# A gated cross-attention block with routed experts, rebuilt: batch-wide attention steps, half-width values, a separate output product, packed expert numbers

## The chip, the cores and the metric

One core of one Trainium2 chip. The metric is the device time of the program in microseconds, median of three executions.

## The reference

```python
x = x + tanh(g_xattn) * attention(layernorm(x), ctx, ctx, Wq, Wk, Wv, Wo, bo)
x = x + tanh(g_ffn) * experts(layernorm(x), router_w, w_gate, w_up, w_down)

# attention: 16 heads of 64, softmax(q k^T / 8) v, then out @ Wo.T + bo
# experts: logits = xt @ router_w.T; the two largest are kept, g = sigmoid of them over their sum
#   out += g_e * ((silu(xt @ w_gate[e]) * (xt @ w_up[e])) @ w_down[e])
```

x and ctx are 32 batches of 128 tokens with 128 features, all float32. There are 8 experts with a hidden width of 256, so 4096 tokens give 8192 pairs of token and expert.

## The kernel before

The kernel has two stages, attention with the router, and the expert tiles. Each engine has a program of its own, written out by hand, and executes it strictly in that order; semaphores tie the programs together.

**Attention.** Two batches make a unit, two units a loop body. A half batch (eight heads) makes a step: `STEPS = 8` per body, 64 in all. The order within a step on TensorE is: scores of the next eight heads; fills of slot A; eight transpositions of the normalized probabilities (`transposes`, L938); fills of slot B; the value products (`values`, L950, 16 float32 instructions for eight heads); fills of slot C. A fill is a piece of other work that goes through the two PSUM banks `pj` in turn: XT transposes the unit's x and context (L869, L872); QK is a quarter of a Q or K projection; V a quarter of a batch's values; X2T transposes the normalized rows for the router (L889), LG computes the logits (L891), RK the ranks within each expert (L896, L898). `fills_at` says which fill stands in which step. A projection is a product of float32 values split into a high and a low part, three products in a row (`product`, L854 to L856).

Wv and Wo are folded in the prologue: for each head the 64x128 pieces are multiplied (`value_weights`, L847), so a head's values are 128 wide, a batch has four V fills and a unit eight, and the value products of all 16 heads add up to the attention output in one bank (`oa` or `ob`).

ScalarE computes the exponentials (L707, one for each head, with its sum), copies the transposed probabilities to SBUF (L715), and some of the fills (L693, L696), and x2T (L698). VectorE finds each head's maximum (L1258), normalizes (L1264, L1266, one multiplication of 128x512 for four heads), copies the other fills (L1181, L1178), adds the output to x (L1207), takes the second norm's statistics (L1210, L1212) and writes `rows` (L1116), and chooses experts (L1125 to L1151). GpSimd computes both inverse roots (L518 to L523, six dependent instructions for a batch or a unit), counts, adds the bias to x (L568), and scatters the rows of a unit to their expert's region in DRAM (L601, four indirect transfers in a row per unit, in the unit's last step, and behind them the next root). The queue of SyncE loads x and context for the unit after next.

**Tiles.** Rows lie sorted by expert, in one region for units 0 to 13 and one for the last two. VectorE plans (`count_tiles`, `find_experts`, `find_first_rows`) which 128 rows make a tile and of which expert: 64 + 16 = 80 tiles, some of them spare. For each tile SyncE loads the rows (ring of 8), TensorE transposes them (L1026), multiplies by gate and up weights (L854 to L856), transposes the product of ScalarE's silu and VectorE (L1043) and multiplies by the down weights (L1051); VectorE scales, GpSimd scatters the result to DRAM (L650). The weights of a tile are addressed by a register: at the start of each loop body of eight tiles TensorE's queue reads ten expert numbers from `expert_of`:

```python
experts = load_values(expert_of[0:1, bass.ds(it * RING, BEHIND + RING)], mybir.EngineType.PE, E - 1)
```

At the end the two results of each token are loaded back in eight groups of four batches (`y12`), each group by two transfers whose pieces are rows of 512 bytes, added to x (L1377, L1380) and stored (L817).

**Prologue.** SyncE's queue loads x, context, Wq, Wk, Wo and Wv as whole tensors, then the experts' weights. Every weight is transposed by TensorE (L838) and split into its high and low part by ScalarE and VectorE.

Of the kernel before, what the change touches and what calls it, by code (L numbers as in the profile page):

```python
# [5 lines left out]
F32 = mybir.dt.float32  # L6
F32R = mybir.dt.float32r
U32 = mybir.dt.uint32
# [14 lines left out]

UB = 2
# [3 lines left out]
STEPS = BB * OB  # L28
# [3 lines left out]

# [12 lines left out]
TB = sum(NTB)  # L48
SPARE = E
# [8 lines left out]
BESIDE = 3  # L58
assert UNITS[0] * UB % GT == 0 and max(SOON, BESIDE) < RING
PLAN_STEPS = 13  # L60
CONSTS = 19
LATE_AT = 5

def fills_at(j, first, last):  # L70


    q, bb, even = j % (UB * OB), j // OB, j % OB == 0
    slots = {"A": [], "B": [], "C": []}
    if not even and not (first and bb < 1):
        slots["A"].append(("X2T", 0, bb - 1))
    if not even and not (first and bb < 1):
        slots["B"].append(("LG", 0, bb - 1))

    due = {  # L80
        0: {"A": [("V", 1)], "B": [("V", 2), ("V", 3)], "C": [("V", 4), ("V", 5)]},
        1: {"A": [("V", 6)], "B": [("V", 7)]},
        2: {}, 3: {},
    }[q]
    ahead = {
        0: {},
        1: {"B": [("XT", 0)], "C": [("QK", 0)]},
        2: {"A": [("QK", 1)], "B": [("QK", 2), ("QK", 3)], "C": [("QK", 4)]},
        3: {"A": [("QK", 5)], "B": [("QK", 6), ("QK", 7)], "C": [("V", 0)]},
    }[q]  # L90
    for s, parts in due.items():
        slots[s] += [(name, part, None) for name, part in parts]
    if q == 3 and not (first and j < 4):
        slots["C"].append(("RK", 0, j // 4 - 1))
    if last and j == UB * OB:
        slots["B"].append(("CT", 0, 0))
    if not (last and j >= UB * OB):
        for s, parts in ahead.items():
            slots[s] += [(name, part, None) for name, part in parts]
    return slots  # L100


def fills_of(first, last):
# [3 lines left out]


PROLOGUE = [(name, part) for name, parts in
            [("WQ", 2), ("XT", 1), ("QK", 8), ("RW", 1), ("V", 1)] for part in range(parts)]  # L110
AHEAD = len(PROLOGUE)
# [4 lines left out]
BASE = AHEAD + N_FIRST - N_MID  # L116
# [3 lines left out]
class Fill:  # L120

# [11 lines left out]

# [3 lines left out]

class Body:  # L140


    def __init__(self, it, first=False, last=False, second=False):
        self.it, self.first, self.last, self.second = it, first, last, second
        self.plan = fills_of(first, last)

    def slot(self, j, s):

        return [(name, part, bb, self.fill(self.plan.index((j, s, n))))
                for n, (name, part, bb) in enumerate(fills_at(j, self.first, self.last)[s])]  # L150

    def fill(self, at):
        return Fill(AHEAD + at) if self.first else Fill(BASE + at, self.it)

    def find(self, name, part, steps):

        for j in steps:
            kind = (False, False) if j < 0 else (self.first, self.last)
            for s, parts in fills_at(j % STEPS, *kind).items():
                for n, entry in enumerate(parts):  # L160
                    if entry[:2] == (name, part):
                        at = fills_of(*kind).index((j % STEPS, s, n))
                        return Fill(BASE - N_MID + at, self.it) if j < 0 else self.fill(at)

    def ahead(self, name, part, us):

        if us == 0 and self.first and not (name == "V" and part > 0):
            return prologue_fill(name, part)
        late = name == "V" and part > 0
        return self.find(name, part, range(4 * us, 4 * us + 2) if late else range(4 * us - 3, 4 * us))  # L170
# [1288 lines left out]
```

## Time and profile before

| what | value |
|---|---|
| three executions | 710.11, 707.94, 708.74 us, median 708.74 |
| profiled execution: span, which is all that the profile gives of its time | 708.5 us |
| TensorE busy | 625.4 us (88%) |
| VectorE busy | 509.8 us (72%) |
| ScalarE busy | 399.0 us (56%) |
| GpSimd busy | 277.4 us (39%) |
| mean granted clock of TensorE | 0.967 |
| bytes moved by DMA | 33.25 MB, mean 47 GB/s |

The span is the time from the first to the last instruction. The busy time of an engine is the union of its instructions; where a group's line gives a sum, it can overlap with another group's of the same engine, since instructions are pipelined. So in a timeline the distance from start to start says what one instruction costs, and its duration is longer. A float32 product is recorded as two instructions.

### The profile page before, as it was taken

What the parts mean: (1) busy time and instruction counts of PE and PEld (TensorE: products, weight loads), DVE (VectorE), ACT (ScalarE), POOL (GpSimd) and SP (SyncE); (2) the same over time, 40 slices, a digit from 0 to 9 for tenths busy, and PEclk for the clock granted to TensorE, in tenths of its full rate; (3) what the DMA queues carried; (4) which work ended last, traced back from release to release, by engine and by line L of the source; (5) the groups of instructions that cost most, each with busy time, mean ns of one, the idle gap of its engine ahead of it and who ended that gap; (6) DMA issues with size and microseconds to landing.
All of it is one profiled execution on the core that took longest, in us unless ns stands there. A gap on an engine that the chain in (4) does not pass through costs nothing.

```text
span 708.5 us, 17379 instructions
## 1 busy us (share of the span) xinstructions
PE 625.4 (88%) x4803; PEld 545.3 (77%) x4804; DVE 509.8 (72%) x1479; ACT 399.0 (56%) x1553; POOL 277.4 (39%) x565
## 2 busy tenths in 40 slices
PE   3899989998989898988989898989897898998981
PEld 3688969797878787887979696878786787777871
DVE  4787868686868686776867786868587565765556
ACT  2476746565556665555656565555565456555550
POOL 4751242424242434333332424242323464556753
PEclk9999999999999999999999999999999899999997
DMA  8300000000000000000000000100001232244387
GB/s 238 108 17 1 17 16 17 17 16 30 0 30 0 30 10 20 15 15 15 15 15 15 15 15 24 36 15 0 16 5 43 66 86 66 83 112 106 87 240 207
DMA packets 48472, 33.25 MB, mean 47 GB/s; under 512 B 5416, under 2 KB 45488, under 8 KB 48432
## 3 DMA queue, kind: packets, MB, share of 16 engines
q1 hardware_dynamic: 39152, 21.10, 11.2%
q0 software_dynamic: 4608, 9.51, 4.0%
q10 hardware_dynamic: 4672, 2.17, 1.1%
q8 instruction: 18, 0.29, 0.2%
q14 instruction: 22, 0.18, 0.1%
HBM read 19.03 MB, written 13.73 MB: 46 GB/s over the span
## 4 chain that ended last, share of the span: by engine, by line
PE 46%; DVE 21%; issue 14%; POOL 11%; DMA 3%; ACT 3%; DVEq 1%; POOLq 1%; SPq 1%; ACTq 0%
PE ob L950 7%; POOL sorted_rows L601 7%; PE pj L854 6%; PE pj L856 4%; PE pj L855 4%; PE pj L1051 4%; PE sa L927 3%; DVE p_buf L1266 2%; PE tb L938 2%; PE ta L938 2%; DVE qkT L1181 2%; DVE neg_maxb L1258 2%; DVE x_all L1207 2%; DVE xcT_lo L1184 1%; PE ta L1026 1%
## 5 line engine op out<-in xcount | busy, mean ns | idle before, releaser
L707 ACT ACTIVATE p_buf<-sa,neg_maxa 128x128 f32<-128x128 f32 x256 | 90.7, 366 | 78.1 <-DVE neg_maxa L1258 75.8
L601 POOL DMA_INDIRECT sorted_rows<-rows,slot x64 | 66.6, 1041 | 166.5 <-DVE rows L1151 128.9
L650 POOL DMA_INDIRECT results<-y,places x80 | 78.0, 975 | 51.6 <-issue 27.9
L707 ACT ACTIVATE p_buf<-sb,neg_maxb 128x128 f32<-128x128 f32 x256 | 93.0, 405 | 0.0
L927 PEld LDWEIGHTS sa<-qkT 64*128 64x128 f32 x512 | 62.5, 189 | 17.0 <-issue 11.2
L927 PE MATMUL sa<-qkT 64*128 64x128 f32 x512 | 74.8, 287 | 0.8 <-DVE qkT L1181 0.8
L927 PE MATMUL sb<-qkT 64*128 64x128 f32 x512 | 74.8, 287 | 0.0
L1181 DVE COPY v<-pj 128x512 f32<-128x512 f32 x80 | 54.6, 687 | 23.3 <-PE pj L856 22.6
L854 PE MATMUL pj<-wvo_hi,xcT_lo 128*128 128x512 f32 x128 | 63.5, 496 | 6.9 <-DVE v L1181 4.5
L518 POOL TENSOR_SCALAR ve<-mv 128x1 f32<-128x1 f32 (+1 forms) x48 | 12.6, 262 | 145.4 <-DVE mv L1212 106.9
L950 PE MATMUL ob<-v,pT_buf 128*128 128x128 f32 x512 | 65.0, 281 | 3.1 <-ACT pT_buf L715 3.0
L950 PEld LDWEIGHTS ob<-v,pT_buf 128*128 128x128 f32 x512 | 61.1, 195 | 5.2 <-issue 3.9
L950 PEld LDWEIGHTS oa<-v,pT_buf 128*128 128x128 f32 x512 | 59.8, 192 | 5.6 <-issue 5.5
L950 PE MATMUL oa<-v,pT_buf 128*128 128x128 f32 x512 | 63.7, 277 | 0.1
L927 PEld LDWEIGHTS sb<-qkT 64*128 64x128 f32 x512 | 62.5, 189 | 0.0
L707 ACT ACTIVATION_READ_ACCUMULATOR p_buf<-sb,neg_maxb 128x1 f32 x256 | 62.2, 243 | 0.0
L696 ACT COPY v<-pj 128x512 f32<-128x512 f32 x48 | 28.1, 586 | 50.8 <-PE pj L856 49.1
L856 PE MATMUL pj<-wvo_hi,xcT_hi 128*128 128x512 f32 x128 | 52.7, 412 | 0.0
L855 PE MATMUL pj<-wvo_lo,xcT_hi 128*128 128x512 f32 x128 | 52.6, 411 | 0.0
L707 ACT ACTIVATION_READ_ACCUMULATOR p_buf<-sa,neg_maxa 128x1 f32 x256 | 52.0, 203 | 0.0
L1266 DVE TENSOR_TENSOR p_buf<-p_buf,rdena 128x512 f32<-128x512 f32 x64 | 49.8, 778 | 2.2
L1116 DVE TENSOR_SCALAR rows<-x_all,mv,rs 128x128 f32 (+1 forms) x64 | 19.2, 344 | 44.4 <-POOL rs L523 44.4
(204 smaller groups left out, 1803.4 us busy)
## 6 DMA issues: line engine op xcount, KB each, us to landing
xt<-sorted_rows SPq DMA_DIRECT2D x80, 65.0 KB, 1.9
qkT<-results SPq DMA_DIRECT2D x16, 256.0 KB, 4.4
x_in<-in_x SPq DMA_DIRECT2D x16, 128.0 KB, 2.2
c_in<-in_ctx SPq DMA_DIRECT2D x16, 128.0 KB, 2.3
out<-qkT ACTq DMA_DIRECT2D x8, 256.0 KB, 2.6
results<-y,places POOLq DMA_INDIRECT x80, 2.3
sorted_rows<-pad_rows SPq DMA_DIRECT2D x2, 520.0 KB
sorted_rows<-pad_rows SPq DMA_DIRECT2D x16, 65.0 KB
```

Source lines behind the costliest of these rows:

```text
L601: nc.gpsimd.indirect_dma_start(sorted_rows[n], bass.IndirectOffsetOnAxis(slot[:, us, b, k:k + 1], axis=0), rows[:, us * UB + b, k, :], Non ...
L650: nc.gpsimd.indirect_dma_start(results, bass.IndirectOffsetOnAxis(places[:, r:r + 1], axis=0), y[:, r, :], None)\
L707: op = nc.scalar.activation(p_buf[:, c, par, i * P:(i + 1) * P], s_ps[c][:, i * P:(i + 1) * P], ACT.Exp, bias=neg_max[c][:, i:i + 1], scal ...
L854: nc.tensor.matmul(outp, ll, rh, start=True, stop=False)
L855: nc.tensor.matmul(outp, lh, rl, start=False, stop=False)
L856: return nc.tensor.matmul(outp, lh, rh, start=False, stop=True)
L927: mm = nc.tensor.matmul(s_ps[c][:, i * P:(i + 1) * P], q[rows, 4 * o + i, tok], k[rows, 4 * o + i, tok], start=True, stop=True)
L938: mm = nc.tensor.transpose(t_ps[c][:, i * P:(i + 1) * P], p_buf[:, c, par, i * P:(i + 1) * P], ident[:, :])
L950: mm = nc.tensor.matmul(o_ps[slot][:, 0:P], pT_buf[:, c, par, i * P:(i + 1) * P], v[:, slot, 8 * o + 4 * c + i, :], start=o == 0 and c == ...
L1051: mm = nc.tensor.matmul(y_ps[r % 2][:, 0:P], hidT[:, r % 2, c * P:(c + 1) * P], wd_flat[:, bass.ds(e * (FC * P) + c * P, P)], start=c == 0 ...
L1181: nc.vector.tensor_copy(projected(name, part, us), fill_ps[f.bank][:, :]).then_inc(pj_moved[f.bank], 1)
L1266: nc.vector.tensor_tensor(p, p, rden[c][:, :].unsqueeze(2).to_broadcast([P, 4, P]), ALU.mult)\
```

## The change

**Attention.** A step is now a batch, `STEPS = 4` per body, 32 in all, and scores run two batches ahead (`AHEAD = 2`). The four score banks hold a whole batch, two banks `m_ps` hold in turn the transposed probabilities, the values and the output. TensorE's step in full:

```diff
+                    for o in range(OB):
+                        for c in range(2):
+                            if (o, c) == (0, 1) and not early:
+                                if not (bd.first and j == 1):
+                                    logits(n - 2, bd.find("X2", 0, j - 1))
+                                pe.wait_ge(out_moved, n)
+                            turn_probs(n, j, o, c)
+                            run("ABCD"[2 * o + c])
+                    run("E")
+                    if not (bd.last and k >= STEPS):
+                        for o in range(OB):
+                            scores(n + AHEAD, k, o, [bd.qk(4 * o + i, k // UB) for i in range(4)])
+                    for o in range(OB):
+                        values(n, j, o, [bd.values(OB * (j % UB) + o, j // UB)])
+                    run("F")
+                    run("G")
+                    output(n)
+                    for name, part, ref, f in bd.slot(j, "H"):
```

Slots A to D hold one Q or K fill each, E the transposition of a unit's inputs or the ranks, F and G one value fill each, H the transposition of `rows` of the batch before. A unit has four value fills. The value products of two heads go to the two column halves of the array, and the output is a product of its own with Wo:

```diff
+                for i in range(4):
+                    for c in range(2):
+                        at = (2 * i + c) * HD
+                        mm = nc.tensor.matmul(m_ps[1 - o][c * HD:(c + 1) * HD, i * P:(i + 1) * P],
+                                              v[:, j // UB % BU, j % UB, o, at:at + HD],
+                                              pT_buf[:, o, c, i * P:(i + 1) * P], start=True, stop=True)
+                mm.then_inc(pv_done, 1)
...
+                pe.wait_ge(oT_ready, OB * (b + 1))
+                for o in range(OB):
+                    for i in range(4):
+                        mm = nc.tensor.matmul(m_ps[0][:, 0:P], oT[:, o, i * P:(i + 1) * P], woT[:, 4 * o + i, :],
+                                              start=o == 0 and i == 0, stop=o == OB - 1 and i == 3)
```

ScalarE copies the values (`move_values`, two for each batch) and the even Q, K and V fills; its exponentials are spread between the copies, 11 of a batch's 16 in the step two before it and 5 in the step before it (`HELD = 11`):

```diff
+                    move_turned(n, 0, 0, early)
+                    run("A")
+                    exp_next(0, 1)
+                    move_turned(n, 0, 1, early)
+                    run("B")
+                    exp_next(1, 2)
+                    move_turned(n, 1, 0, early)
+                    run("C")
+                    exp_next(2, 3)
+                    move_turned(n, 1, 1, early)
+                    run("D")
+                    exp_next(3, 16 - HELD)
+                    run("E")
+                    exp_new(0, 2)
+                    move_values(n, 0)
+                    exp_new(2, 4)
+                    move_values(n, 1)
+                    run("F")
+                    exp_new(4, 6)
...
+                    run("G")
+                    exp_new(6, 16 if bd.last and j == 1 else HELD)
+                    if not (early or bd.last and j == STEPS - 1):
+                        move_x2(bd.find("X2", 0, j))
```

VectorE copies the odd fills. It normalizes a batch one step ahead, three multiplications of four; GpSimd does the fourth at the end of its step (`normalize_last`), and scatters one batch (two transfers) in each step, with the root of the second norm ahead of them:

```diff
+                    if q == 1 and not (bd.first and us == 0):
+                        count_unit(bd.unit(us - 1), (us + 1) % BU)
+                    if not (bd.first and j == 0):
+                        root_x2(bd.batch(j - 1))
+                    if q == 1 and not (bd.last or bd.ending and us == 1):
+                        root_x(bd.unit(us + 3))
+                    if q == 0 and not bd.first:
+                        address_unit(bd.unit(us - 2), us, None if bd.second else 16 * K * (bd.it - 1))
...
+                        scatter_batch(us, q)
+                    if q == 1 and not bd.last:
+                        residual(bd.unit(us + 2), us, 16 * bd.it + 32)
+                    if not (bd.last and j + 1 >= STEPS):
+                        normalize_last(bd.batch(j) + 1, j + 1)
```

**Prologue.** Wq and Wk are loaded in halves, each with its own semaphore, x and context of the first unit by ScalarE's queue; the product of Wv and Wo is gone. TensorE does some dummy products (`keep_busy`: 6, 9, 3) between the first transpositions. Before the first step it has done Q, K and V of unit 0, half of Q and K of unit 1, and the scores of two batches:

```diff
+PROLOGUE = [("XT", 0, 0)] + [("QK", k, 0) for k in range(8)] + [("V", 0, 0), ("V", 1, 0), ("XT", 0, 1), ("RW", 0, 0),
+            ("V", 2, 0), ("V", 3, 0)] + [("QK", k, 1) for k in range(4)]
```

**Tiles.** One tile fewer in each region, `TILES = [t - 1 for t in NT]`, 63 + 15 = 78. Eight expert numbers are packed into one word of three bits each; TensorE's program is written out for all tiles in place of a loop, reads a word once for eight tiles, two tiles ahead, and takes each number out by a shift and a mask:

```diff
+                return (words[w] >> (3 * digit)) & (E - 1)
...
+                gate_up(t, expert(t))
+                ahead = word_of(t + SOON)[0] if t + SOON < N_TILES else 0
+                if ahead not in words:
+                    if ahead == NTB[0]:
+                        pe.wait_ge(plan, 2 * PLAN_STEPS)
+                    load_word(ahead)
```

The 15 late tiles have a buffer of their own and are loaded at once. VectorE's planning for the late region is cut into pieces that stand in different tiles. Results are laid out so that a token's eight rows of a group are contiguous, 4 KB for each partition; a group is one transfer, and seven of the eight are issued from ScalarE's queue during the last tiles:

```diff
+        by_token = results[0:K * TOKENS].rearrange("(g p n) d -> g p (n d)", g=NG, p=P)
+            eng.dma_start(y12[:, g, :, :].rearrange("p k d -> p (k d)"), by_token[g]).then_inc(y12_loaded[g], 16)
```

## Rows read from the trace of the kernel before

**Rows 1.** Busy time by stretch, whole core; columns: engine busy us (instructions), granted clock, DMA share.
```profile
260.00:320.00 60.00, 54.39 (x435) 47.48 (x434) 45.20 (x123) 35.44 (x146) 22.43 (x56) 0.97 0.06 18
```

**Rows 2.** Timeline of TensorE in attention; columns: start us, duration us, operation, [idle before].
```profile
302.74 0.30 PE L889 MATMUL pj<-ident,rows 128*128 128x128 f32 x1 [1.81 <-DVE rows L1116]
...
336.56 0.33 PE L889 MATMUL pj<-ident,rows 128*128 128x128 f32 x1 [2.27 <-DVE rows L1116]
...
338.10 1.06 PE L938 MATMUL tb<-ident,p_buf 128*128 128x128 f32 x4
```

**Rows 3.** Waits, whole span: who waited for whom, us in total, times, longest.
```profile
PE pj L889 <- DVE rows L1116: 28.9, 14, 2.5
```

**Rows 4.** Timeline of TensorE, 319 to 345 us.
```profile
319.66 0.60 PE L938 MATMUL ta<-ident,p_buf 128*128 128x128 f32 x4
...
320.54 0.29 PE L891 MATMUL pj<-rwT,x2T 128*128 128x8 f32 x2
320.70 0.39 PE L854 MATMUL pj<-xcT_hi,wq_lo 128*128 128x256 f32 x1
...
321.50 0.28 PE L854 MATMUL pj<-xcT_hi,wk_lo 128*128 128x256 f32 x1
...
322.19 1.95 PE L950 MATMUL ob<-v,pT_buf 128*128 128x128 f32 x16
323.97 0.29 PE L896 MATMUL pj<-count,before 128*128 128x16 f32 x2
...
331.56 0.48 PE L854 MATMUL pj<-wvo_hi,xcT_lo 128*128 128x512 f32 x1
...
332.34 0.39 PE L854 MATMUL pj<-wvo_hi,xcT_lo 128*128 128x512 f32 x1
...
343.87 0.37 PE L927 MATMUL sa<-qkT 64*128 64x128 f32 x1
343.88 0.37 PE L927 MATMUL sb<-qkT 64*128 64x128 f32 x1
...
344.96 0.38 PE L854 MATMUL pj<-xcT_hi,wk_lo 128*128 128x256 f32 x1
```

**Rows 5.** Timeline of ScalarE, 319 to 322 us.
```profile
319.48 0.37 ACT L707 ACTIVATE p_buf<-sa,neg_maxa 128x128 f32<-128x128 f32 x1
...
320.87 0.60 ACT L715 COPY pT_buf<-ta 128x512 f32<-128x512 f32 x1
321.34 0.62 ACT L715 COPY pT_buf<-tb 128x512 f32<-128x512 f32 x1
```

**Rows 6.** VectorE: a group by form (busy us, mean ns), then one line of its timeline.
```profile
L1266 DVE TENSOR_TENSOR p_buf<-p_buf,rdenb 128x512 f32<-128x512 f32 x64 | 44.8, 701 | 2.2
...
316.35 1.04 DVE L1266 TENSOR_TENSOR p_buf<-p_buf,rdena 128x512 f32<-128x512 f32 x1
```

**Rows 7.** GpSimd: a group by form, then one line of its timeline.
```profile
L615 POOL TENSOR_TENSOR wgu_lo<-x_all,wgu_hi 128x512 fp32r<-128x512 f32 x8 | 10.9, 1358 | 0.6
...
316.11 0.73 POOL L568 TENSOR_TENSOR x_all<-x_in,bo_t 128x256 f32 x1
```

**Rows 8.** Tile stage: instructions on xt (durations, first and last start), then TensorE's timeline.
```profile
L1026 PE MATMUL ta<-ident,xt x80: 272/273/448, 555.0 to 689.3; 128*128 128x128 f32 x80
...
611.73 0.32 PE L1026 MATMUL ta<-ident,xt 128*128 128x128 f32 x1 [1.08 <-issue]
...
614.88 0.27 PE L1026 MATMUL ta<-ident,xt 128*128 128x128 f32 x1
...
616.36 0.27 PE L1026 MATMUL ta<-ident,xt 128*128 128x128 f32 x1
```

**Rows 9.** Timeline of TensorE in the prologue.
```profile
9.47 1.94 PE L838 MATMUL pj<-ident,p_buf 128*128 128x128 f32 x8 [9.47 <-DMA p_buf<-in_L_xattn_Wq]
...
15.88 0.36 PE L854 MATMUL pj<-xcT_hi,wq_lo 128*128 128x256 f32 x1 [0.85 <-issue]
```

**Rows 10.** Timeline of TensorE at the end.
```profile
694.14 1.42 PE L1051 MATMUL pj<-wd,hidT 128*128 x8
```

More of the change, by code:

```diff
@@ L155, in find @@
[L155 to L170, printed above, removed]
@@ L742, in body, with exp_next @@
-                    more = not (bd.last and j == STEPS - 1)
+                    n = bd.batch(j)
+                    us, q = divmod(j, UB)
                     def run(s):
-                        for name, part, _, f in bd.slot(j, s):
-                            move(name, part, f, bd.unit_of(name, part, j), s)
+                        for name, part, ref, f in bd.slot(j, s):
+                            move(name, part, f, ref)
+                    def exp_next(a, b):
+                        if not (bd.last and j + AHEAD >= STEPS):
+                            exps(n + 1, j + 1, range(HELD + a, HELD + b), bd.first and j == 0)
@@ L970, in _ @@
+            pe.wait_ge(w_moved, 6)
+            fill("V", 0, 0, prologue_fill("V", 0), None)
+            scores(0, 0, 1, [prologue_fill("QK", k) for k in range(4, 8)], early=True)
+            fill("V", 1, 0, prologue_fill("V", 1), None)
+            fill("XT", 0, 1, prologue_fill("XT", 0, 1), None)
+            turn_weights(3)
             f = prologue_fill("RW", 0)
@@ L998, in body @@
-                    run("A")
-                    transposes(n, j % 2, first=bd.first and j == 0)
-                    run("B")
-                    bb, o = divmod(j, OB)
-                    values(n, bd.batch(bb), bb % UB, o, j % 2,
-                           [bd.ahead("V", 4 * (bb % UB) + 2 * o + h, j // 4) for h in range(2)], early=bd.first and bb < UB)
-                    run("C")
+                    n = bd.batch(j)
+                    k = j + AHEAD
+                    early = bd.first and j == 0
@@ new lines, in normalize_next @@
+                    def normalize_next(o):
+                        if not (bd.last and j + 1 >= STEPS):
+                            normalize(n + 1, j + 1, o)
+                    ends = bd.last and j + AHEAD >= STEPS
+                    if first:
+                        stats_x(2, 0, 32)
+                    else:
+                        add_attention(bd.batch(j - 1))
+                    if not first:
+                        stats_x2(bd.batch(j - 1))
+                    if ends:
+                        normalize_next(0)
@@ new lines, in body @@
+                    run("B")
+                    if q == 1 and not (bd.last or bd.ending and us == 1):
+                        stats_x(bd.unit(us + 3), (us + 1) % BU, 16 * ((us + 3) // 2 + 1) + 16 * bd.it)
+                    if q == 0 and not bd.first and not (bd.last and j == 2):
+                        gate_unit(bd.unit(us - 2), us)
+                    if first:
+                        norm_x(2, 0)
+                    run("D")
+                    if not ends:
+                        for c in range(2):
+                            find_max(n + AHEAD, 0, c)
@@ new lines, in body @@
+                    run("E")
+                    if not ends:
+                        for c in range(2):
+                            find_max(n + AHEAD, 1, c)
+                    if bd.last and j == 3:
+                        find_first_rows(0)
+                    if not first:
+                        norm_x2(bd.batch(j - 1), (j - 1) % BB, None if bd.first or (bd.second and j == 0) else
+                                16 * K * (bd.it + (-1 if j == 0 else 0)))
+                    if not ends:
+                        normalize_next(0)
```

1030 lines of the change are left out of this document (558 added, 472 removed).

## The prediction

> **What bounds the kernel now.** I read the busy time by stretches first. In a minute of steady attention (260 to 320 us) TensorE is busy 54.39 of 60 us, VectorE 45.20, ScalarE 35.44, GpSimd 22.43, at a granted clock of 0.97 and with the DMA engines at 6% [rows 1]. So attention is TensorE's; VectorE is the next, nobody else is near, and transfers don't matter there. The granted clock below 1 led me to TensorE's timeline [rows 2]: two transpositions of `rows` for the router start at 302.74 and 336.56, so a unit of two batches takes 33.8 us, 16.9 a batch. Both had waited (1.81 and 2.27 us), and the eight transpositions after the second run at half clock: four take 1.06 us at 338.10 where they take 0.60 at 319.66 [rows 4]. The waits view has this wait 14 times, 28.9 us in all [rows 3]. It is the second norm: GpSimd's root for a batch stands behind four scatters of the unit before, so `rows` is late and TensorE, in order, stands still. One unit loses some 2.1 us of standing and, by eye over the 3.5 us that follow, 1.6 of slow clock.
>
> The rest is work. From start to start on TensorE's timeline [rows 4]: eight transpositions 319.66 to 320.54, 0.88 us, 0.44 for four; a Q or K fill 0.80 (320.70 to 321.50), 0.69 where another fill stands before it, 0.78 on average; a value fill 0.78 (331.56 to 332.34); the value products of eight heads 1.78 (322.19 to 323.97); the scores of eight heads 1.09 (343.87 to 344.96). A unit has 8 fills Q/K, 6.2; 8 fills V, 6.2; 32 heads of scores, 4.4, of transpositions, 3.5, of values, 7.1; and 1.6 of small products. That is 29.0; with 3.7 of standing and slow clock 32.7 of the 33.8.
>
> **The change on TensorE, per batch.**
> - Values: Wv and Wo are no longer folded into one 128x128 matrix a head, so V is 64 wide and a unit has 4 value fills, not 8. Per batch 2 x 0.78 = 1.56 in place of 3.12.
> - Value products: 64 columns of weights a head, two heads in the two column halves. That column halves run side by side no row of before shows. Row halves do: the scores of heads a and b start at 343.87 and 343.88 [rows 4]. Bounds: as those pairs, 2 x 1.09 = 2.18 a batch, or one after the other as the present products, 3.56 (and not less than 2.18, since the streamed columns are the same). I take 2.18, the nearest row by form.
> - Output product: eight more f32 products 128x128 a batch with Wo, as many as one half batch of values now: 1.78.
> - Unchanged: scores 2.18, transpositions 4 x 0.44 = 1.76, Q and K 4 x 0.80 = 3.20 (each now stands alone between transpositions, so no 0.69), context and rank 0.40, router 0.30.
>
> Sum 13.36 us a step, where work alone is 14.5 now. The larger gain is the standing. TensorE no longer asks for `rows` of a batch in the middle of the next one but at the end of the step after; the root is GpSimd's second thing in a step and only two scatters stand in one step. By my tally the norm is written some 3 us before it is wanted, so 2.1 + 1.6 per unit go too.
>
> **What the other engines do in such a step, and what is late next.** ScalarE: four exponentials take 1.39 us (319.48 to 320.87), 0.35 each, a copy of 128x512 0.47 (320.87 to 321.34) [rows 5]. Per batch 16 exponentials 5.6; four transposed blocks 1.9; two value blocks, new, 0.95; two Q/K and one V 1.4; the rest 0.7: 10.5 of 13.4. VectorE: a 512 wide operation takes 0.70 [rows 6], some 0.60 from start to start. It loses 5 of 11 copies a unit and one of four multiplications a batch, (2.5 + 1) x 0.6 = 2.1; from 45.20/60 x 16.9 = 12.7 to 10.6. GpSimd gains that multiplication, 1.36 by the nearest row [rows 7]; with two scatters and one or two roots it has 7 to 11 us a step.
>
> I laid the four queues beside each other over one step, in order, with these prices. TensorE's new waits: the second transposition waits for VectorE to add the output of the batch before (behind it all fills of the step are queued). The output ends as the step begins, the add is through 0.5 to 1.0 later, TensorE arrives at 1.4. Value products wait for ScalarE's fourth copy: 2 us of slack. The output product waits for two value copies, which stand behind exponentials that need VectorE's maximum: two value fills (1.5) cover it, slack 0.9. The scores of half b wait for ScalarE's last exponentials: slack 0.6. Nothing is late, but three hand-overs have under a microsecond. I give them 0.35 a step: 13.7. Bounds: 0 (13.4) and 1.5, a whole cover of value fills lost (14.9).
>
> Steps: 29 full ones, 29 x 13.7 = 397. The last three lack Q/K fills, the last two also scores and V, and run by latency; 10 each, 30.
>
> **Prologue.** Now the first transposition waits until 9.47 for all of Wq and the first projection starts at 15.88 [rows 9]. With halves the first half arrives some 2 us earlier, but the norm of x, its GpSimd root and four copies still stand ahead; I put the first projection at 11.5. Then come 12 Q/K and 4 V fills and the scores of two batches, 12 x 0.8 + 4 x 0.8 + 4 x 1.09 = 17 us, plus weights, 3: the first step at 32, bounds 29 and 36 (ScalarE has 27 exponentials and some 15 copies, 16.5 us, in the same stretch). The dummy products before it cost nothing, as TensorE stands there. The fills done there are those that the later steps lack.
>
> **Tiles.** First transposition 555.0 [rows 8], last product ends 694.14 + 1.42 = 695.6 [rows 10]: 140.6 us for 80 tiles, 1.76 each. Undisturbed a tile takes 1.48 (614.88 to 616.36); every eighth stands 1.08 while ten expert numbers are read (611.73, released by issue) [rows 8]. One packed word in place of ten, read in the middle of a tile with products queued behind: 9 x 1.08 = 9.7 go. Two tiles less: 3.0. VectorE's planning in pieces and late tiles fetched at once: 3, a rough half of the waits left. 140.6 - 15.7 = 125. Shifts and masks for each tile are new work for TensorE's queue; no row shows them. Bounds 0 and 0.14 a tile (the 1.08 spread over eight): 0 to 11; I take 0, as products are in flight while they run.
>
> **End.** 708.5 - 695.6 = 12.9 now. Results lie so that a group is one contiguous load and seven of eight are fetched early: 1.5 less, bounds 0 and 3. Between attention and tiles 2, as now.
>
> Sum: 32 + 397 + 30 + 2 + 125 + 11.4 = 597.4. It is made against a span of 708.5, and the median of the three timed executions is 708.74, 0.2 above: 597 stands.
>
> A rule that speaks against it: "TensorEngine Tiling (Array Packing)" of the Trainium skill, Key Properties, says that a change of tiling mode drains TensorE. In the trace the first pair of scores takes 0.1 more than the later ones, which lies in the 1.09 above. By the rule each step has one more mode than now, at most 0.2, 603 in all; by the row nothing is added.
>
> **Rivals.**
> 1. Hand-overs. A step costs 14.5 to 15.5 because ScalarE's strict order lets copies stand behind exponentials that wait for the maximum. For: three slacks under 1 us, ScalarE at 78%, VectorE at 79%, and even now VectorE and TensorE wait for each other in pieces of 0.2 to 0.8. Against: every ring has a fill as cover. At 15.0: + 1.3 x 30 = 39, 636.
> 2. Column halves run one after another: + 1.4 x 32 = 44, 641. For: no row shows them. Against: row halves do pair.
> 3. GpSimd's multiplication and VectorE's block each other. VectorE's multiplication takes 1.04 at 316.35, in which GpSimd adds for 0.73 from 316.11, where the mean is 0.70 [rows 6, 7]. If each step loses the whole 1.36 at the seam, 0.8 of it falls past the slack before the second transposition: + 0.8 x 30 = 24, 621. Against: VectorE issues first there. "SBUF — State Buffer" of the Trainium skill (the row on running DVE and GpSimd together) says that the second to issue is blocked until the first is through; the pair agrees in sign.
> 4. Slower. ScalarE and TensorE alternate instead of overlapping: seven blocks a step go through two PSUM banks (four transposed, two of values, one output). If ScalarE's 10.5 stood bare beside TensorE's scores, values, output and V (7.7), a step were 18.2: + 4.5 x 30 = 135, 732. It decides from 17.4 a step on. Against: scores use banks of their own, and the exponentials run a batch ahead.
> 5. The tile part doesn't bring what it says (register work eats it): + 11, 608; inside the range.
>
> **How the numbers follow.** Forecast (with rival 5 in it) 0.64, hand-overs 0.21, column halves 0.06, blocking 0.05, slower 0.04. Predicted 597. The low end takes 13.3 a step, 29 for the prologue and 6 more off the tiles: 597 - 12 - 3 - 6 = 576. The high end takes in hand-overs at 15.0, blocking and the column case, 642; outside are the worst hand-overs and the slow case. A measurement here tells 0.3%, 2 us, from no change; everything but rival 4 is far faster: 0.95, 0.01, 0.04.
>
> **What will show it.** Value products of a and b starting within 0.02 us of each other, 1.09 for eight heads. No idle before the transposition of `rows`, and a clock of 1.00 through attention. A unit of 27.4 us. No `issue` waits of 1 us among the tiles. Steps above 14.5 with TensorE idle before an output or a second transposition would show rival 1 or 3 and make the prediction wrong, as would a first step after 38.

## The result, and the profile after

The changed kernel takes 574.02 us (571.47 to 575.2) where the kernel before takes 708.48 (707.94 to 710.11): a ratio of 0.8082, 95% interval 0.805 to 0.8115. The forecast was 597, range 576 to 642, so it was wrong: the time is 23 us below the value and 2 us below the low end. The direction and the cause held; the size of a step did not. The profiled execution has a span of 569.7 us, and the readings below are made against that.

The page of the changed kernel: span, busy time of each engine, TensorE's granted clock in 40 slices, and the engines' shares of the chain that ended last.
```profile
span 569.7 us, 17783 instructions
...
PE 539.7 (95%) x5115; PEld 493.2 (87%) x5115; DVE 429.3 (75%) x1361; ACT 433.1 (76%) x1624; POOL 313.7 (55%) x602
...
PEclk9999999999999999999999999999999999999995
...
PE 87%; DVE 3%; ACT 3%; issue 2%; DMA 2%; POOL 2%; POOLq 0%; DVEq 0%; ACTq 0%; SPq 0%
```
TensorE is busy 95% of the span and is 87% of the chain. Steady attention, a stretch of 60 us (columns as in [rows 1], to which it answers):
```profile
242.00:302.00 60.00, 60.00 (x636) 56.83 (x634) 50.21 (x154) 52.84 (x207) 30.83 (x67) 1.00 0.06 20
```
TensorE went from 54.39 of 60 us to all 60, and the clock from 0.97 to 1.00. ScalarE went from 35.44 to 52.84, VectorE from 45.20 to 50.21: both are nearer to a bound than before, and neither is one.

One step of one batch on TensorE, from one transposition of `rows` to the next (start us, duration us, operation, [idle before]); it answers to [rows 2] and [rows 4].
```profile
310.35 0.27 PE L981 MATMUL pj<-ident,rows 128*128 128x128 f32 x1
310.45 0.60 PE L1052 MATMUL m<-ident,p_buf 128*128 128x128 f32 x4
310.81 0.36 PE L943 MATMUL pj<-xcT_hi,wq_lo 128*128 128x256 f32 x1
311.01 0.28 PE L944 MATMUL pj<-xcT_lo,wq_hi 128*128 128x256 f32 x1
311.13 0.28 PE L945 MATMUL pj<-xcT_hi,wq_hi 128*128 128x256 f32 x1
...
311.60 0.28 PE L1020 MATMUL pj<-rwT,x2T 128*128 128x8 f32 x2
311.74 0.64 PE L1052 MATMUL m<-ident,p_buf 128*128 128x128 f32 x4
312.14 0.39 PE L943 MATMUL pj<-xcT_hi,wk_lo 128*128 128x256 f32 x1
...
315.76 0.37 PE L1036 MATMUL sa<-qkT 64*128 64x128 f32 x1
315.77 0.37 PE L1036 MATMUL sb<-qkT 64*128 64x128 f32 x1
315.98 0.27 PE L1036 MATMUL sa<-qkT 64*128 64x128 f32 x1
...
317.75 1.97 PE L1066 MATMUL m<-pT_buf,v 128*64 128x128 f32 x32
319.65 0.50 PE L943 MATMUL pj<-wv_hi,xcT_lo 128*128 128x512 f32 x1
...
321.14 1.95 PE L1012 MATMUL m<-woT,oT 128*128 128x128 f32 x16
322.92 0.27 PE L981 MATMUL pj<-ident,rows 128*128 128x128 f32 x1
```
No row has an idle time. The step lasts 322.92 - 310.35 = 12.57 us, and every second one 12.48. Its parts, from start to start:

| part | forecast | measured |
|---|---|---|
| four quads of transpositions | 1.76 | 0.36 + 0.40 + 0.35 + 0.35 = 1.46 |
| Q and K, four fills | 3.20 | 3.18 |
| context, rank, router, `rows` | 0.70 | 0.53 + 0.14 + 0.10 = 0.77 |
| scores, 16 heads | 2.18 | 317.75 - 315.76 = 1.99 |
| values, 16 heads | 2.18 | 319.65 - 317.75 = 1.90 |
| V, two fills | 1.56 | 321.14 - 319.65 = 1.49 |
| output product | 1.78 | 322.92 - 321.14 = 1.78 |
| hand-overs | 0.35 | 0 |
| step | 13.7 | 12.57 |

### The profile page after: what moved, and what is told of

It reads as the page before. It is cut to its first block, busy times and chain, and to the rows that moved or that the text cites. A ratio compares the mean times of both kernels' runs of the same rounds, so it can differ in the third digit from the quotient of the medians.

```text
span 569.7 us, 17783 instructions
## 1 busy us (share of the span) xinstructions
PE 539.7 (95%) x5115; PEld 493.2 (87%) x5115; DVE 429.3 (75%) x1361; ACT 433.1 (76%) x1624; POOL 313.7 (55%) x602
## 3 DMA queue, kind: packets, MB, share of 16 engines
q1 hardware_dynamic: 30048, 17.03, 11.5%
## 4 chain that ended last, share of the span: by engine, by line
PE 87%; DVE 3%; ACT 3%; issue 2%; DMA 2%; POOL 2%; POOLq 0%; DVEq 0%; ACTq 0%; SPq 0%
PE sa L1036 10%; PE m L1066 10%; PE m L1012 9%; PE m L1052 9%; PE pj L943 9%; PE pj L945 7%; PE pj L944 7%; PE pj L1197 5%; PE sb L943 2%; PE sa L943 2%; PE sb L945 2%; PE sb L944 2%; PE sa L945 1%; PE sa L944 1%; PE m L1169 1%
## 5 line engine op out<-in xcount | busy, mean ns | idle before, releaser
L700 POOL DMA_INDIRECT results<-p_buf,places x78 | 75.9, 973 | 37.3 <-issue 22.0
L1052 PE MATMUL m<-ident,p_buf 128*128 128x128 f32 x512 | 77.6, 275 | 2.4 <-ACT pT_buf L766 1.4
L766 ACT COPY pT_buf<-m 128x512 f32<-128x512 f32 x128 | 77.1, 603 | 3.1 <-PE m L1052 2.4
L1012 PEld LDWEIGHTS m<-woT,oT 128*128 128x128 f32 x512 | 61.9, 192 | 4.2 <-ACT oT L770 1.9
L1355 DVE COPY qkT<-pj 128x512 f32<-128x512 f32 x64 | 44.1, 689 | 26.8 <-PE pj L945 26.7
L1012 PE MATMUL m<-woT,oT 128*128 128x128 f32 x512 | 62.5, 275 | 1.4 <-ACT oT L770 1.4
L1052 PEld LDWEIGHTS m<-ident,p_buf 128*128 128x128 f32 x512 | 60.0, 146 | 3.6 <-issue 2.1
L1066 PE MATMUL m<-pT_buf,v 128*64 128x128 f32 x1024 | 63.0, 276 | 0.0
L1066 PEld LDWEIGHTS m<-pT_buf,v 128*64 128x64 f32 x1024 | 55.2, 137 | 4.0 <-issue 0.3
L1197 PE MATMUL pj<-wd,p_buf 128*128 x312 | 48.0, 276 | 0.1
```

What stands on the lines that cost most here:

```text
L700: nc.gpsimd.indirect_dma_start(results, bass.IndirectOffsetOnAxis(places[:, r:r + 1], axis=0), y[:, r, :], None)\
L766: nc.scalar.copy(pT_buf[:, o, c, :], m_ps[1 - c][:, :]).then_inc(probsT_ready[c], 1)
L1012: mm = nc.tensor.matmul(m_ps[0][:, 0:P], oT[:, o, i * P:(i + 1) * P], woT[:, 4 * o + i, :], start=o == 0 and i == 0, stop=o == OB - 1 and ...
L1052: mm = nc.tensor.transpose(m_ps[1 - c][:, i * P:(i + 1) * P], p_buf[:, c, (OB * j + o) % PRING, i * P:(i + 1) * P], ident[:, :])
L1066: mm = nc.tensor.matmul(m_ps[1 - o][c * HD:(c + 1) * HD, i * P:(i + 1) * P], v[:, j // UB % BU, j % UB, o, at:at + HD], pT_buf[:, o, c, i ...
L1197: mm = nc.tensor.matmul(y_ps[r % 2][:, 0:P], hidT[:, r % 2, c * P:(c + 1) * P], wd_flat[:, bass.ds(e * (FC * P) + c * P, P)], start=c == 0 ...
```

## The experiments

Differences are to the changed kernel's median of 574.02 us, unless spans are named. Its profiled execution is its shortest (569.7; the fastest timed one 571.47), so differences of spans come out larger by up to 4 us; both are given where it matters. The kernel before was run again beside each group of experiments and took 710.2 us (experiments 1, 2, 4, 5), 710.4 (3, 7, 8, 9) and 712.6 (6, 10, 11), so a difference of 2 or 3 us between medians of different groups shows nothing by itself; where it matters, the ratio to the kernel before stands beside it, 0.8082 (0.805 to 0.8115) for the changed kernel.

**1. The kernel before, with the scatters one step later.** GpSimd's four scatters stand behind the root for the second norm, not ahead of it; the last unit's stand behind the loop.
```diff
 (GpSimd, before)
-                    if j % 4 == 3:
-                        ...
-                            scatter_unit(ru, (us + 1) % BU, ...)
+                    if j % 4 == 0 and not bd.first:
                         us = j // 4
+                        scatter_unit(bd.unit(us - 2), us, ...)
```


> The kernel before with one change: GpSimd's four scatters of a unit move one step back, behind the roots instead of ahead of them; nothing else. Theory (the wait for the second norm was worth what rows 2 and 3 show): the 28.9 us that TensorE stood before the transposition of `rows` go, and with them the stretches at half clock, some 1.6 us a unit; 15 units x 3.7 = 55 us at most, so 655 to 670. Rival A (the wait is taken over by the next thing in the unit, VectorE's copies, since VectorE is busy 45 of 60 us): only a third comes back, 690 or more. Rival B (the scatters, now later, delay the first tiles): the gain in attention is seen in the trace, but the tile stage starts late.

Measured: 667.37 us (666.74 to 668.62), ratio 0.9393 (0.937 to 0.9416). The same stretch as [rows 1]:
```profile
260.00:320.00 60.00, 58.62 (x489) 51.44 (x488) 50.19 (x136) 39.25 (x162) 21.61 (x56) 1.00 0.05 17
```
TensorE is busy 58.62 of 60 us at a clock of 1.00. The first tile starts at 512.3 where it was 555.0 [rows 8]; the tile stage takes 140.7 for 140.6, so the later scatters delay no tile. So the late norm with its slow clock was worth 42 us, about 30% of the whole gain, and it could have been had without the rest of the change. My 2.1 + 1.6 us a unit, over 14 units, says 52: the right place, 10 us too much.

**2. The changed kernel, column halves in series.** Four heads of one half, then four of the other.
```diff
-                for i in range(4):
-                    for c in range(2):
+                for c in range(2):
+                    for i in range(4):
                         at = (2 * i + c) * HD
```


> The changed kernel, with the value products in another order: the four heads of the first column half, then the four of the second, so neighbours never differ in their half. The same products, the same result. Theory (column halves run side by side, as the forecast took it): without pairs the 16 heads cost twice the time, 3.5 us or more in place of 1.9 a batch; TensorE bounds each step, so 32 x 1.7 = 54 us, some 628. Rival (pairs gain nothing on column halves and the 1.9 us has another reason): no change, 574.

Measured: 593.84 us (591.96 to 594.74), 20 more, not 54. Its timeline of TensorE:
```profile
305.49 2.57 PE L1066 MATMUL m<-pT_buf,v 128*64 128x128 f32 x32
307.98 0.50 PE L943 MATMUL pj<-wv_hi,xcT_lo 128*128 128x512 f32 x1
```
and the value products of this batch that start after the first four and before the last four, as a group:
```profile
L1066 PE MATMUL m<-pT_buf,v x24: 272/273/323, 306.0 to 307.3; 128*64 128x128 f32 x24
```
A batch of values takes 2.49 where pairs take 1.90 and a true series would take some 3.6 (experiment 3). The first four and the last four of the 32 instructions start some 0.11 us apart, as in one half alone. The 24 between them take 1.48 us (305.97 to 307.45), 0.06 each, as pairs do. So the two halves overlap over most of the batch, and not only at the change from one to the other (first at 305.974 and 305.980). How TensorE brings them together isn't shown. I had taken "in series" for "one after another"; the order of issue alone doesn't make it so.

**3. The changed kernel, both heads in one column half.** The second head of a pair lands on the first; half of the heads' values are left out.
```diff
-  mm = nc.tensor.matmul(m_ps[1 - o][c * HD:(c + 1) * HD, i * P:(i + 1) * P],
+  mm = nc.tensor.matmul(m_ps[1 - o][0:HD, i * P:(i + 1) * P],
```


> The changed kernel, with the value products of both heads of a pair written to the same column half (the second overwrites the first, so half of the heads is left out of the output). The run before, with four heads of one half and then four of the other, still overlapped where the half changes (2.49 us a batch against 1.90). Theory (two halves in flight at once are what the pairs gain): with one half alone 32 passes of 0.109 us follow each other, 3.5 us a batch, + 1.6 x 32 = 51 us, some 625. Rival (the narrow weights alone make a pass cheaper than 0.109): at most the 594 of the run before.

Measured: 628.64 us (627.64 to 630.42), 54.6 more, 1.7 us a step. The value products of this kernel, as a group within 0.8 us, and on the timeline of TensorE:
```profile
L1066 PE MATMUL m<-pT_buf,v x6: 272/272/323, 314.5 to 315.1; 128*64 128x128 f32 x6
```
```profile
314.52 3.71 PE L1066 MATMUL m<-pT_buf,v 128*64 128x128 f32 x32
318.16 0.51 PE L943 MATMUL pj<-wv_hi,xcT_lo 128*128 128x512 f32 x1
```
and the same group of the changed kernel within 0.7 us:
```profile
L1066 PE MATMUL m<-pT_buf,v x12: 272/273/324, 305.2 to 305.8; 128*64 128x128 f32 x12
```
Six products start in 0.6 us with one half, twelve with two. A batch takes 3.64 against 1.90. The same bank region written twice is not what costs here: one half goes at 0.11 us an instruction, as the full-width value products of the kernel before do (1.78 us for 16, [rows 4]), so narrow weights alone gain nothing either. Products in different column halves do run side by side, and this is what lets the change have a product with Wo of its own: 1.90 + 1.78 = 3.68 us a batch stand where 3.56 stood before. Without the pairing the change would pay 54 us for it.

**4. The changed kernel, products of the V fills twice.**
```diff
+   for _ in range(2 if bd is not None else 1):
        mm = product(bank[:, :], [... xcT_hi, xcT_lo], [... w_hi[2], w_lo[2]])
```


> The changed kernel, with the three products of each value fill computed twice into the same bank in every full step: TensorE then has the value work of the kernel before (four fills a batch), without its copies. Theory (a step is the sum of TensorE's work, nobody waits): two fills of 0.70 us more a batch, 30 batches, + 42 to 46 us, some 618. Rival (the value fills are cover for ScalarE's copies, and there is hidden slack elsewhere in the step): less than half of it.

Measured: 613.08 us (613.02 to 614.6), 39 more. The stretch of steady attention:
```profile
242.00:302.00 60.00, 60.00 (x595) 56.29 (x594) 43.29 (x134) 48.97 (x190) 28.91 (x61) 1.00 0.06 18
```
TensorE still never stands, and what it got more to do comes out in full: 39 us by the medians, a little under the 42 expected, and 43 by the spans (612.8), 1.3 to 1.4 a step over 30 steps. This is the price of work on TensorE alone, and read backwards it is the worth of the two V fills a batch that the change took away: about 40 us.

**5. The changed kernel, each value copy of ScalarE twice.**
```diff
                 act.wait_ge(pv_done, OB * b + o + 1)
+                nc.scalar.copy(oT[:, o, :], m_ps[1 - o][:, :]).then_inc(extra, 1)
+                act.wait_ge(extra, OB * b + o + 1)
```


> The changed kernel, with each of ScalarE's two copies of the values done twice, the second after the first has ended: some 0.65 us more for each, 1.3 us more per step just ahead of the output product. It asks how much slack there is where the forecast had put three hand-overs under 1 us. Theory (the slack at the output product is the 0.9 us of the forecast and the one before a score product 0.6): TensorE stands 0.4 to 0.7 a step, + 13 to 22 us. Rival (ScalarE's order has more play, it is busy 52.5 of 60 us, so 1.5 us a step are free): + 5 us or less.

Measured: 603.32 us (602.56 to 603.85), 29 more, above both. Waits of TensorE in this kernel (who waited for whom, us in total, times, longest), and a line of its timeline:
```profile
PE m L1015 <- ACT oT L773: 22.2, 32, 1.5
```
```profile
317.22 2.05 PE L1015 MATMUL m<-woT,oT 128*128 128x128 f32 x16 [0.64 <-ACT oT L773]
```
All 32 output products now wait for the copy. In the changed kernel the copy stands so:
```profile
307.49 0.59 ACT L770 COPY oT<-m 128x512 f32<-128x512 f32 x1
```
It ends at 308.08, and the output product starts at 308.56: a slack of 0.48 us, not the 0.9 that I had counted. Where TensorE does wait, it starts 0.05 after the copy's end, so 0.43 is cover. The second copy starts 0.62 behind the first, 1.24 for the two, which leaves 0.81 bare. And so it is: from the value products to the output product there are 4.20 us in place of 3.39 (medians of the 32 batches). The idle row shows only 0.64 of it. The output product itself takes 1.89 from start to start in place of 1.78. Together that is 0.92 a step, 29 us over 32.

**6. The changed kernel, GpSimd's multiplication back on VectorE.**
```diff
-                    if (o, c) == BY_POOL and not early:
-                        continue
...
-                    if not (bd.last and j + 1 >= STEPS):
-                        normalize_last(bd.batch(j) + 1, j + 1)
```


> The changed kernel, with GpSimd's one multiplication of 128x512 in each step given back to VectorE, ahead of nothing else. Theory (GpSimd's multiplication and VectorE's blocking each other cost nothing now, and VectorE, busy 49 of 60 us, has room for 0.6 us more a step): within 4 us of 574. Rival A (VectorE's end of step was on the edge: the add of the output is 0.6 us later and TensorE waits for it): + 6 to 15 us. Rival B (the blocking was a cost): 3 us or more faster.

Measured: 591.27 us (589.71 to 592.68), 17 more, 16 by the ratio (0.831): over the 6 to 15 of rival A, and far from the theory. Waits of TensorE in this kernel, and two lines of its timeline:
```profile
PE m L1050 <- DVE x_all L1376: 5.9, 13, 0.6
```
```profile
326.43 0.65 PE L1050 MATMUL m<-ident,p_buf 128*128 128x128 f32 x4 [0.44 <-DVE x_all L1376]
327.18 0.39 PE L941 MATMUL pj<-xcT_hi,wk_lo 128*128 128x256 f32 x1
```
The second quad of a step waits for VectorE to add the output of the batch before. From the router's product to this quad there are 12.4 us over 27 steps in place of 3.8. And from the quad to the K fill behind it there are 0.75 in place of 0.40. That is a second wait, of the fill: it writes the bank that holds the router's logits `lg`, which VectorE copies out behind its add. No idle row of TensorE's products shows it, but the rows of its weight loads do, here and in the changed kernel:
```profile
PEld pj L941 <- DVE lg L1285: 9.2, 27, 0.4
```
```profile
PEld pj L943 <- DVE lg L1287: 0.3, 1, 0.3
```
8.6 for the quad and 9.2 for the fill make up the 17 (18 by the spans). The first is the hand-over that I had priced as a risk, with the right waiter and releaser; the second I hadn't seen. The multiplication on GpSimd is what keeps both away.

**7. The kernel before with fixed expert numbers.** Every tile takes the number from a constant in place of its register, so wrong experts' weights are used.
```diff
-                experts = load_values(expert_of[...], PE, E - 1)
+                experts = [(r - BEHIND) % E for r in range(BEHIND + RING)]
```


> The kernel before, with constants in place of the ten expert numbers that TensorE's queue reads at the start of each body of eight tiles (so the tiles use the wrong experts' weights). Theory (nine reads of 1.08 us stand bare): 9 to 11 us less, 698. Rival (a tile's other waits fill the gap, or register arithmetic is part of the 1.48 us of a tile): under 4 us, or over 15.

Measured: 706.66 us (702.25 to 708.58), ratio 0.9942 (0.9914 to 0.9969). The tile stage takes 136.5 us, from 557.2 to 693.7, 4 less. Waits of TensorE in the tile stage, before:
```profile
PE ta L1026 <- issue: 5.9, 7, 1.1
PE ta L1026 <- DVE xtT_lo L1355: 4.2, 5, 1.6
PE ta L1026 <- DMA xt<-sorted_rows: 3.3, 3, 1.7
```
and with fixed numbers:
```profile
PE ta L1026 <- DVE xtT_lo L1355: 5.2, 5, 1.6
PE ta L1026 <- DMA xt<-sorted_rows: 4.2, 4, 1.6
```
The seven `issue` waits (5.9 us) are gone, and the two others took 1.9 of it over. My 9 x 1.08 = 9.7 for these reads was more than twice what they are worth.

**8. The changed kernel with fixed expert numbers.** The same for the packed words: no read of words, no shift, no mask, wrong experts' weights.
```diff
-                words[w] = load_values(packed[...], PE, E ** RING - 1)[0]
+                words[w] = 0
...
-                return (words[w] >> (3 * digit)) & (E - 1)
+                return t % E
```


> The changed kernel, with constants in place of the packed words, shifts and masks (wrong experts' weights again). Theory (shifts and masks run while products are in flight, and a word is read with products queued behind it): no more than 2 us less. Rival (register work is part of what makes many tiles 1.5 to 1.9 us apart in place of 1.47): 5 to 12 us less.

Measured: 567.93 us (567.5 to 568.19), 6.1 less, ratio 0.8008 (0.7979 to 0.8037); the spans differ by 3.5. The tile stage takes 124.8 us (428.0 to 552.8) against 128.7. So register work costs 4 us in the tile stage, 0.05 a tile, where I had taken nothing. The edit also turns the weights' addresses from registers into constants, so shifts, masks, word reads and register addresses are not told apart.

**9. The changed kernel, gates of the last unit without a change of table.** They are made as silu(x) / x, so ScalarE's table of the tile stage serves.
```diff
-            gate_exps(NUNIT - 1, BU - 1)
-            act.wait_ge(table_in, 1)
-            bring_silu()
+            act.wait_ge(chosen_ready, NUNIT)
+            nc.scalar.activation(g_exp[...], topv[...], ACT.Silu)
...
+                    nc.vector.reciprocal(g_sig[...], topv[...])
+                    nc.vector.tensor_tensor(g_sig[...], g_sig[...], g_exp[...], ALU.mult)
```


> The changed kernel, with the gates of the last unit taken as silu(x)/x, for which ScalarE's table is in place during the tiles, in place of the exponential, whose table is loaded and then silu's again (twice 1.28 us; the next tile comes 3.00 and 2.58 us after the one before in place of 1.47). Theory (TensorE stands for want of ScalarE there and nothing covers it): 2 to 3 us less, 571. Rival (the ring of tiles behind it makes the time up, since other tiles wait for planning anyway): within 1 us.

Measured: 570.61 us (570.2 to 572.93), ratio to the kernel before 0.8054 (0.8027 to 0.8082). Transpositions of tiles on TensorE's timeline in the changed kernel:
```profile
464.84 0.27 PE L1169 MATMUL m<-ident,xt 128*128 128x128 f32 x1
467.84 0.31 PE L1169 MATMUL m<-ident,xt 128*128 128x128 f32 x1
470.42 0.30 PE L1169 MATMUL m<-ident,xt 128*128 128x128 f32 x1 [0.91 <-DVE xtT_lo L1587]
```
and here:
```profile
468.35 0.31 PE L1168 MATMUL m<-ident,xt 128*128 128x128 f32 x1
469.86 0.27 PE L1168 MATMUL m<-ident,xt 128*128 128x128 f32 x1
```
One of the two long tiles (2.58 us) is a normal one now (1.51); the one of 3.0 (464.84 to 467.84) stays, 3.04 here, so the tables are not its cause. The tile stage is 127.6, 1.1 less, and the spans differ by 1.0. The medians differ by 3.4, but the two intervals of the ratio overlap: it is the fastest version run that computes all, and whether it is faster than the changed kernel stays open.

**10. The changed kernel without the dummy products of the prologue.**
```diff
-            keep_busy(6)
...
-            keep_busy(9)
...
-            keep_busy(3)
```


> The changed kernel without the 18 dummy products before the first projections. Theory (they fill time in which TensorE waits for weights, and what they do is keep its clock up): without them the first transpositions and projections run at half clock, + 0.5 to 3 us. Rival (the transpositions of weights alone keep the clock, or the waits hide it): within 0.5 us.

Measured: 574.42 us (573.22 to 575.4), 0.4 more, ratio 0.8071 (0.8045 to 0.8097); the spans differ by 1.7. TensorE's timeline of this kernel:
```profile
11.34 0.55 PE L943 MATMUL pj<-xcT_hi,wq_lo 128*128 128x256 f32 x1 [1.49 <-DVE xcT_lo L1355]
11.69 0.42 PE L944 MATMUL pj<-xcT_lo,wq_hi 128*128 128x256 f32 x1
```
and of the changed one:
```profile
10.73 0.36 PE L943 MATMUL pj<-xcT_hi,wq_lo 128*128 128x256 f32 x1 [0.82 <-DVE xcT_lo L1358]
10.93 0.28 PE L944 MATMUL pj<-xcT_lo,wq_hi 128*128 128x256 f32 x1
```
Products do take 0.42 in place of 0.28 without the dummies, up to 14.7 us. That this is the clock is the expectation's reading and isn't shown: the profile gives a granted clock of 1.00 for that stretch. With the first projection 0.6 later, 1.8 us are left at the first tile (429.3 against 427.5); the timed medians don't show it.

**11. The changed kernel with 80 tiles.**
```diff
-TILES = [t - 1 for t in NT]
+TILES = [t for t in NT]
```


> The changed kernel with 80 tiles in place of 78, the two more being spare ones. Theory (a tile costs what TensorE works on it): + 2 x 1.47 to 1.65 = 3 to 3.3 us. Rival (a spare tile costs more, its load and scatter being late): + 5 us or more.

Measured: 574.81 us (574.28 to 576.76), 0.8 more, ratio 0.8075 (0.8048 to 0.8102). The tile stage takes 131.8 (428.5 to 560.3) against 128.7: 3.1 for two tiles, as forecast (3.0), on the profiled executions. The timed executions, which were in another group than the changed kernel's, don't tell it from nothing.

## Why the prediction was wrong, and where it was right

**The step that failed: "Steps: 29 full ones, 29 x 13.7 = 397."** Measured from the first step at 32.47 to the end of the 29th at 398.0, they take 365.6 us, 12.6 a step. This is 32 us less, more than the 27.7 by which the profiled sum was missed. The composition was right and the sizes were not, each a little too large:
- Hand-overs, 0.35 x 29 = 10 us. I had no row for them and set them from slacks counted. TensorE stands 2.0 us in the first step and 0.2 in the 28 behind it. Experiments 5 and 6 show that the hand-overs are real and narrow (0.43 us of cover, not 0.9, at the value copies; 17 us when VectorE gets one multiplication more), but a slack that isn't used up costs nothing. Zero was the right value.
- Transpositions, 0.30 x 29 = 9 us. I halved the 0.88 of eight. Half of an eight isn't a quad: a row of the kernel before that I hadn't looked for gives it (timeline of TensorE, before):
```profile
312.42 0.60 PE L938 MATMUL tb<-ident,p_buf 128*128 128x128 f32 x4
312.77 0.36 PE L854 MATMUL pj<-xcT_hi,wq_lo 128*128 128x256 f32 x1
```
The quad right before a fill takes 0.35; in [rows 4] the router's product follows, and the first quad of an eight takes 0.44 (311.98 to 312.42).
- Scores and values, (0.19 + 0.28) x 29 = 14 us. Twice the 1.09 of eight heads [rows 4] pays the entry twice. In the step above the first pair takes 315.98 - 315.76 = 0.22, a later one 0.11, and the last 0.21 until the value products start. With 16 heads in a row the entry and the way out are paid once. For values, which I priced by the scores, it is the same: 1.90, not 2.18.
- V fills, 0.07 x 29 = 2 us.

These are 35 us. The small products, 0.07 a step above the forecast, take 2 back, and the first step, which lasts 14.9, another 2; every second step is 0.09 shorter than the one shown, which adds 1. Without the 0.35 the forecast was still 13.36 a step, 0.8 above the one measured, and the low end of the range counted 13.3. So it is the work rows, some 22 us, that put the time below the range, and the range had no room for rows that are too large.

**Rivals.** Hand-overs (1), halves one after another (2) and blocking (3) all fell: no idle, twelve starts in 0.6 us, and a step of 12.57. The case slower than before (4) fell with them: ScalarE has 52.84 of 60 us and its exponentials lie beside TensorE's work. Of rival 2, experiment 3 gives the price, 54.6, where I had 44.

The scores' 1.99 hold 0.11 us at the entry and 0.10 at the way out. The first product of a Q fill behind a quad pays nearly the same, 311.01 - 310.81 = 0.20, where the next takes 0.12, and there both groups use the whole array. "TensorEngine Tiling (Array Packing)" of the Trainium skill, Key Properties, has a change of tiling mode drain the engine. The trace doesn't tell such a drain from what any group pays at its entry. And the count was off: a batch changes the mode three times now (to row halves, to column halves, back), where two groups of scores changed it four times. So nothing was to be added for it.

**The prologue** was right: first step at 32.47 for 32. The first projection is at 10.73, forecast 11.5. The steps' end: the first tile starts at 427.5, 398.0 plus 29.1 for the last three (forecast 30) and 0.4 (forecast 2). TensorE's timeline has the waits of latency that I expected there, such as:
```profile
412.10 0.39 PE L1020 MATMUL pj<-rwT,x2T 128*128 128x8 f32 x2 [1.24 <-ACT x2T L744]
```

**Tiles** came out at 128.7 us for 125. The step that failed is "I take 0" for the register work: experiment 8 gives it 4 us, as much as the gap, within the bounds of 0 to 11. Beneath it two of my terms were off against each other: the packed word saves less than 9.7 (experiment 7: 4 in the kernel before), so planning in pieces and the early fetch of late tiles must save more than 3. That is what is left over; no run shows it, nor which piece it belongs to.

**The end** was to get 1.5 us shorter and got 0.6 longer: 569.7 - 556.2 = 13.5 for 12.9. The chain of the changed kernel (start us, us, what):
```profile
558.41 2.40 DMA results<-p_buf,places
...
561.02 4.13 DMA qkT<-results
```
Last scatter, one load, and the adds behind it: the seven groups fetched early were never on this path. The same chain in the kernel before:
```profile
697.74 2.37 DMA results<-y,places
...
700.60 3.74 DMA qkT<-results
```
The load of one contiguous piece takes 4.13 where the former one took 3.74. I should have taken off nothing.

**The sum.** 32.5 + 365.6 + 29.1 + 0.4 + 128.7 + 13.5 = 569.8, which is the span of 569.7 but for rounding. Of the 138.8 us between the two spans, 127.5 lie ahead of the first tile, 11.9 in the tiles, and the end gave 0.6 back. Of the 127.5, 43 are the norm in time (experiment 1) and some 40 the V fills (experiment 4). The other 45 I didn't separate; shorter entries, the prologue, and what the engines hand over in the last steps are candidates, and no run shows their shares.

## What to carry to other kernels

When a change lets an engine run without a stop, sum its work from rows with the neighbours that it will have: an operation's price is the distance to the next start of another form, and halving or doubling a group carries its entry cost along. An allowance for hand-overs belongs in the range and not in the value, unless the queues laid side by side show one that is late. Before a kernel is rebuilt, look for the one wait that also slows the clock: here moving four GpSimd instructions by one step was worth 42 of the 134 us. When a group seems to take longer than it should and has no idle row, look at the weight loads' waits too.

## What the runs showed that I had not expected

- Products in different column halves overlap even when the order of issue isn't alternating: 2.49 us for a batch in series of four, between 1.90 (pairs) and 3.64 (one half only), with 24 of 32 starts as close as in pairs.
- An idle row of TensorE's products understates what a wait costs. In experiment 5 the row has 0.64 us and the product comes 0.81 later. In experiment 6 the waits view of the products has 5.9 us and the time 17; a wait of 9.2 stands only in the rows of the weight loads.
- GpSimd and VectorE slow each other when both read two tiles. In the changed kernel GpSimd's addition of 128x256 takes 1.21 us beside a multiplication of VectorE that started 0.36 earlier and takes 0.98; alone they take 0.73 and 0.69. Their timelines:
```profile
310.21 1.21 POOL L591 TENSOR_TENSOR x_all<-x_in,bo_t 128x256 f32 x1
```
```profile
309.85 0.98 DVE L1473 TENSOR_TENSOR p_buf<-p_buf,rdena 128x512 f32<-128x512 f32 x1
```
In the kernel before GpSimd started first, kept its 0.73, and VectorE took 1.04 [rows 6, 7]. "SBUF — State Buffer" of the Trainium skill (the row on running DVE and GpSimd together) has the second to issue blocked until the first is through. The kernel before agrees, in that only the second takes longer. The changed kernel agrees for the second, but its first takes 0.3 us longer too. It never reached TensorE in the changed kernel.
- Without the dummies TensorE's first products take 0.42 in place of 0.28, until 14.7 us, and this costs under 2 us in all (experiment 10).
